# An attention, MoE, state-space and MoE kernel: the last loop weight pair's late steps, the rounds of quantized rows and the sums at the end rearranged

## The edit

- Pair 9's addition onto the grid, subtraction and restoring on GpSimd, its clip on VectorE and its transposes on TensorE move behind the scan: the two GpSimd steps behind the third normalization, the clip ahead of the fourth, the restoring behind pair 10's scaling, the transposes between the last gate and the ranks.
- The eight tiles are quantized in rounds of 2, 2, 2, 1, 1 and no longer 1, 2, 2, 2, 1. The products of the shared expert, which stood between the rounds, follow all of them.
- ScalarE places the row numbers right behind the scores, ahead of the shared expert's Silu.
- The additions onto the grid of the two late pairs go from GpSimd to VectorE, as do the subtractions of the last two units.
- The four shared sums are computed two and two ahead of the last two units' quantized rows, no longer behind them, in other PSUM banks.

Each hunk is shown with one line around its edits; the declaration of one semaphore is left out.

```diff
@@ -103,7 +103,7 @@
         up_g, up_v, pair_a = banks("up_g", [7, 6]), banks("up_v", [0, 2]), banks("pair_a", [4, 5])
-        last_v = banks("last_v", [0, 1, 2, 3])
+        last_v = banks("last_v", [1, 2, 3, 7])
         x = sb("x_rows", [P, TT, H])
@@ -253,7 +253,7 @@
-        XCHUNKS = [1] + [2] * ((TT - 2) // 2) + [1]
+        XCHUNKS = [2] * ((TT - 2) // 2) + [1, 1]
         assert sum(XCHUNKS) == TT
@@ -269,6 +269,7 @@
         NU = len(UNITS)
+        POOL_SUBS = NU - 2
         unit_pair = [sum(UNITS[:i]) for i in range(NU)]
@@ -364,6 +365,7 @@
         AFTER = 20
+        LOOP_LAST = PAIRS_W - WLATE - 1
         SLOTS_PE = (E0 + 1) * IC
@@ -387,7 +389,7 @@
-            return j < PAIRS_W - WLATE and begun(j) + WLAG < steps_before(k + 1)
+            return j < LOOP_LAST and begun(j) + WLAG < steps_before(k + 1)
@@ -707,9 +709,10 @@
                 s += 1
-            while done_w < PAIRS_W - WLATE:
-                weights_transposed(done_w, hid_a)
-                done_w += 1
+                if done_w < LOOP_LAST and begun(done_w) + WLAG < s:
+                    weights_transposed(done_w, hid_a)
+                    done_w += 1
+            assert done_w == LOOP_LAST
@@ -749,6 +752,7 @@
             mm.then_inc(late_v.filled, 1)
+            weights_transposed(LOOP_LAST, late_a)
             pe.wait_ge(hits_ready, 1)
@@ -813,6 +817,14 @@
+            def shared(b):
+                bank = last_v.take(pe, f"shared{b}")
+                for t in range(2):
+                    for k in range(HC):
+                        mm = nc.tensor.matmul(bank[:, t * H:(t + 1) * H], shT[:, k, (2 * b + t) * P:(2 * b + t + 1) * P],
+                                              swT[1][:, k, :], start=(k == 0), stop=(k == HC - 1))
+                mm.then_inc(last_v.filled, 1)
+
             rows_transposed(0)
@@ -825,20 +837,16 @@
                         weights_transposed(j, pair_a)
+                if k >= NU:
+                    pe.wait_ge(up_v.emptied, NU - 1)
+                    pe.wait_ge(up_g.emptied, len(up_g.turn) - 1)
+                    shared(2 * (k - NU))
+                    shared(2 * (k - NU) + 1)
                 if k >= 2:
...
                     up_values(k + 1)
-
-            pe.wait_ge(up_v.emptied, NU)
-            for b in range(B):
-                bank = last_v.take(pe, f"shared{b}")
-                for t in range(2):
-                    for k in range(HC):
-                        mm = nc.tensor.matmul(bank[:, t * H:(t + 1) * H], shT[:, k, (2 * b + t) * P:(2 * b + t + 1) * P],
-                                              swT[1][:, k, :], start=(k == 0), stop=(k == HC - 1))
-                mm.then_inc(last_v.filled, 1)
@@ -1015,7 +1023,7 @@
                 s += 1
-            while done_w < PAIRS_W - WLATE:
+            while done_w < LOOP_LAST:
                 take_w(done_w, hid_a)
@@ -1029,12 +1037,13 @@
             nc.scalar.activation(r8[1][:], r8[0][:], ACT.Exp, scale=-1.0).then_inc(score_ready, 1)
+            act.wait_ge(own_ready, 1)
+            act.wait_ge(wv_ready, PAIRS_W - 1)
+            nc.scalar.copy(xq[:, :, :, H:HR].bitcast(F32).rearrange("p t k o -> p (t k o)"), own_row[:]).then_inc(own_placed, 1)
+            take_w(LOOP_LAST, late_a)
             for c in range(HC):
...
                     nc.scalar.activation(shu[:, c, h * 512:(h + 1) * 512], empty(late_a, f"sh0{c}{h}"), ACT.Silu).then_inc(late_a.emptied, 1)
-            act.wait_ge(own_ready, 1)
-            act.wait_ge(wv_ready, PAIRS_W)
-            nc.scalar.copy(xq[:, :, :, H:HR].bitcast(F32).rearrange("p t k o -> p (t k o)"), own_row[:]).then_inc(own_placed, 1)
@@ -1330,7 +1339,7 @@
                 new, scaled, rounded = begins_at(s), begins_at(s - 1), begins_at(s - 3)
-                if rounded == PAIRS_W - WLATE - 1:
+                if rounded == LOOP_LAST:
                     rounded = None
@@ -1355,7 +1364,6 @@
                 if s == STEPS - 1:
-                    weight_clip(PAIRS_W - WLATE - 1)
                     normed()
@@ -1376,6 +1384,7 @@
             weight_scales(PAIRS_W - 2)
+            weight_clip(LOOP_LAST)
             normed()
@@ -1447,6 +1456,7 @@
             dve.wait_ge(wv_ready, PAIRS_W)
+            dve.wait_ge(wq_ready, LOOP_LAST + 1)
             for q, n in enumerate(XCHUNKS):
@@ -1470,15 +1480,18 @@
-                if q >= 2 * HC:
-                    continue
-                c, h = divmod(q, 2)
-                src = empty(late_v, f"sh2{c}{h}")
-                dve.wait_ge(late_a.emptied, late_a.count(f"sh0{c}{h}"))
-                v.tensor_tensor(shT[:, c, h * 512:(h + 1) * 512], src, shu[:, c, h * 512:(h + 1) * 512], ALU.mult).then_inc(late_v.emptied, 1)
-
-            weight_grids(PAIRS_W - 2)
-            weight_grids(PAIRS_W - 1)
+            for c in range(HC):
+                for h in range(2):
+                    src = empty(late_v, f"sh2{c}{h}")
+                    dve.wait_ge(late_a.emptied, late_a.count(f"sh0{c}{h}"))
+                    v.tensor_tensor(shT[:, c, h * 512:(h + 1) * 512], src, shu[:, c, h * 512:(h + 1) * 512], ALU.mult).then_inc(late_v.emptied, 1)
+
+            late = range(PAIRS_W - WLATE, PAIRS_W)
+            for j in late:
+                weight_grids(j)
+            for j in late:
+                dve.wait_ge(wm_ready, j + 1)
+                v.tensor_tensor(w_val[own(j)], w_val[own(j)], w_grid[own(j)], ALU.add).then_inc(late_on_grid, 1)
             weight_clip(PAIRS_W - 2)
@@ -1514,7 +1527,12 @@
                     dve.wait_ge(dstep, on_grid)
-                    v.scalar_tensor_tensor(wide_of(hsum[(i - 1) % 2], i - 1), values(i - 1), -QMAX, m, ALU.max, ALU.add).then_inc(up_v.emptied, 1)
+                    add = v.scalar_tensor_tensor(wide_of(hsum[(i - 1) % 2], i - 1), values(i - 1), -QMAX, m, ALU.max, ALU.add)
+                    add.then_inc(up_v.emptied, 1)
+                    if i - 1 >= POOL_SUBS:
+                        dve.wait_ge(hlow_ready, i - 1)
+                        dve.wait_ge(up_v.emptied, i)
+                        v.tensor_tensor(wide_of(hlow[(i - 1) % 2], i - 1), wide_of(hsum[(i - 1) % 2], i - 1), m, ALU.subtract).then_inc(hlow_ready, 1)
                 if new:
@@ -1626,17 +1644,22 @@
                                              in_offset=bass.IndirectOffsetOnAxis(ap=from_u[:, t:t + 1], axis=0)).then_inc(ld_got[t], 16)
+                    break
                 weight_on_grid(j)
...
                 weight_off_grid(j)
-                if j == PAIRS_W - WLATE - 1:
-                    inverse_root(2)
                 weight_restored(j)
+            inverse_root(2)
+            pool.wait_ge(tok_ready, 3 * TT)
+            weight_on_grid(LOOP_LAST)
+            weight_off_grid(LOOP_LAST)
             inverse_root(3)
             late = range(PAIRS_W - WLATE, PAIRS_W)
-            for j in late:
-                weight_scaled(j)
+            pool.wait_ge(tok_ready, 4 * TT)
+            weight_scaled(late[0])
+            weight_restored(LOOP_LAST)
+            weight_scaled(late[1])
@@ -1649,13 +1672,13 @@
             for j in late:
-                weight_on_grid(j)
+                pool.wait_ge(late_on_grid, j - late[0] + 1)
                 weight_off_grid(j)
             for i in range(NU + 1):
-                if i < NU:
+                if i < POOL_SUBS:
                     pool.wait_ge(up_v.emptied, i + 1)
```

More of the change, by code:

```diff
@@ L327, in xattn_moe_ssm_moe @@
         wscale_step, wgrid_step, wscale_ready, wv_ready, wm_ready, wr_ready, wq_ready = sem("wscale_step"), sem("wgrid_step"), sem("wscale_ready"), sem("wv_ready"), sem("wm_ready"), sem("wr_ready"), sem("wq_ready")
-        wclip_ready = sem("wclip_ready")
+        wclip_ready, late_on_grid = sem("wclip_ready"), sem("late_on_grid")
         sz_ready = sem("sz_ready")
```

## What the kernel has to compute

```python
x = x + _L0_xattn_ref(_layernorm(x), ctx_1024, ...)
x = x + _L0_ffn_ref(_layernorm(x), gate_weight, wi, wo)          # top-1, 8 experts
x = x + _L1_xattn_ref(ctx_1024, _layernorm(x), ...)              # scan of 16 states; y * silu(z)
x = x + _L1_ffn_ref(_layernorm(x), gate_w, w13, w2, sw1, sw2, sw3, expert_bias)

def mxfp8_qdq(x):                                                # blocks of 32
    amax = jnp.max(jnp.abs(xb), axis=-1, keepdims=True)
    scale = jnp.exp2(jnp.clip(jnp.floor(jnp.log2(amax)) - 8.0, -127.0, 127.0))
    q = jnp.clip(xb / scale, -448.0, 448.0).astype(jnp.float8_e4m3fn)
    return (q.astype(x.dtype) * scale).reshape(shp)

# _L1_ffn_ref
scores = jax.nn.sigmoid(xf @ gate_w.T)
_, sel = jax.lax.top_k(scores + expert_bias, 2)                  # 2 of 8 experts
routed = xf[order // 2] * ts_sorted[:, None]                     # sorted by expert
h13 = jax.lax.ragged_dot(mxfp8_qdq(routed), jnp.swapaxes(mxfp8_qdq(w13), 1, 2), counts)
h = jax.nn.silu(h1) * h3
routed_out = jax.lax.ragged_dot(mxfp8_qdq(h), jnp.swapaxes(mxfp8_qdq(w2), 1, 2), counts)
shared = jax.nn.silu(xf @ sw1.T) * (xf @ sw3.T) @ sw2.T
return shared + unsorted.sum(axis=1)
```

## The kernel as it stood

| what | value |
|---|---|
| median of 3 runs | 437.55 us (436.76 to 438.4) |
| profiled execution, its own time | 438.79 us |
| span of its profile | 437.0 us |
| VectorE busy | 361.7 us (83%) |
| TensorE (PE) busy | 286.3 us (66%) |
| GpSimd (POOL) busy | 196.9 us (45%) |
| ScalarE (ACT) busy | 174.1 us (40%) |
| single products into x_rows (L1323) from 258.44 us and from 260.70 us | 2.00 us, 0.46 us |
| the last scan step, 271.11 us, ends | 273.39 us |
| last read of the states (L1218) ends | 279.0 us |
| product that waits for the last transposed state (L1367) begins | 283.26 us |
| last normalization (L1113) begins | 291.70 us |
| values of the last gate reach VectorE (L1388) | 304.33 us |
| rounds of quantized rows on VectorE | 316.42 to 344.5 us |
| a product of the shared expert between the rounds (L1478) | 0.68 us |
| first matmul on routed rows (L774) | 352.53 us |
| last scatter of results issued | 422.51 us |

### Profiler output for the unedited kernel

The page is one execution under the profiler, slowest core; times in us unless marked ns, Lnnn a source line. Parts: engine busy times, 40 slices in busy tenths (PEclk is TensorE's granted clock), DMA queues, the critical chain, the costliest instruction groups (busy, mean ns, idle before and its releaser), DMA issues. The chain is left out here.

```text
span 437.0 us, 4967 instructions
## 1 busy us (share of the span) xinstructions
PE 286.3 (66%) x1662; PEld 220.6 (50%) x1662; DVE 361.7 (83%) x542; ACT 174.1 (40%) x268; POOL 196.9 (45%) x142
## 2 busy tenths in 40 slices
PE   4997986325969979988988523638780056554381
PEld 2554545114759969977987313538330044342260
DVE  0927769899999987998999999795899769999326
ACT  6532467160854474657566000514010036532310
POOL 5442454581334342424243871131017682588860
PEclk9999976555899998999999555555696559985568
DMA  7995200015104562557310310020001141011208
GB/s 179 363 316 66 96 2 0 25 60 187 43 27 145 213 218 84 174 202 265 98 50 24 120 48 0 2 72 0 1 6 48 43 109 38 14 48 58 72 7 285
DMA packets 37434, 41.61 MB, mean 95 GB/s; under 512 B 4328, under 2 KB 33057, under 8 KB 37410
## 3 DMA queue, kind: packets, MB, share of 16 engines
q1 hardware_dynamic: 34978, 36.04, 26.7%
q0 software_dynamic: 2432, 5.26, 3.6%
HBM read 31.83 MB, written 10.51 MB: 97 GB/s over the span
## 5 line engine op out<-in xcount | busy, mean ns | idle before, releaser
L1211 DVE TENSOR_TENSOR_SCAN early<-early 128x1024 f32<-128x1024 f32 x27 | 61.7, 2285 | 0.0
L571 PE MATMUL psum<-bc,sel 96*128 96x512 bf16 x64 | 27.9, 445 | 38.7 <-DVE early L1218 24.4
L659 PE MATMUL psum<-xdT,ring 128*128 128x160 f32 x256 | 45.7, 305 | 4.5 <-ACT hT L966 4.3
L672 PE MATMUL psum<-hT,ring 128*128 128x160 f32 x256 | 46.4, 308 | 2.6 <-ACT xdT L970 2.4
L1218 DVE TENSOR_TENSOR early<-psum,early 128x1024 f32<-128x1024 f32 x32 | 38.7, 1210 | 7.4 <-PE psum L580 6.6
L580 PE MATMUL psum<-identf,early 128*128 128x128 f32 x256 | 40.4, 310 | 5.9 <-DVE early L1218 5.9
L659 PEld LDWEIGHTS psum<-xdT,ring 128*128 128x128 f32 x256 | 39.7, 193 | 6.0 <-ACT hT L966 4.8
L580 PEld LDWEIGHTS psum<-identf,early 128*128 128x128 f32 x256 | 36.4, 163 | 10.5 <-DVE early L1218 6.3
L672 PEld LDWEIGHTS psum<-hT,ring 128*128 128x128 f32 x256 | 39.1, 195 | 3.9 <-ACT w13T L907 2.8
L1203 DVE TENSOR_TENSOR early<-psum,du 128x1024 f32<-128x1024 f32 x32 | 38.8, 1215 | 0.0
L895 ACT ACTIVATE early<-delta,aneg 128x510 f32<-128x510 f32 x54 | 34.4, 709 | 7.4 <-DVE spare L1313 7.3
(11 more groups left out here) (269 smaller groups left out, 694.3 us busy)
## 6 DMA issues: line engine op xcount, KB each, us to landing
ring<-in_L_ffn_wi_dram SPq DMA_DIRECT2D x8, 1024.0 KB, 8.5
ring<-in_L_ffn_wo_dram SPq DMA_DIRECT2D x8, 1024.0 KB, 5.7
wraw<-in_L_ffn_w_dram SPq DMA_DIRECT2D x7, 512.0 KB, 3.7
early<-in_L_ffn_w_dram SPq DMA_DIRECT2D x5, 512.0 KB, 3.5
ring<-chosen_out SPq DMA_DIRECT2D x8, 256.0 KB, 4.4
routed<-zeros SPq DMA_DIRECT2D x1, 1548.0 KB, 17.1
u<-routed SPq DMA_DIRECT2D x5, 258.0 KB, 3.1
dispatched<-zeros SPq DMA_DIRECT2D x1, 1280.0 KB, 14.3
```

Source lines behind the costliest of these rows:

```text
L571: nc.tensor.matmul(bank, sel[:, n if which == "B" else NS + n, :], bc3[:, h * HALF:(h + 1) * HALF], start=True, stop=True).then_inc(bc_v.f ...
L659: mm = nc.tensor.matmul(hidden.bank[:, j * CAP:(j + 1) * CAP], ring_wi[e % 2][:, c, i * P:(i + 1) * P], xdT[:, c, e * CAP:(e + 1) * CAP], ...
L672: mm = nc.tensor.matmul(outputs.bank[:, c * CAP:(c + 1) * CAP], ring_wo[e % 2][:, k, c * P:(c + 1) * P], hT[:, e % 2, k, :], start=(k == 0 ...
L1211: v.tensor_tensor_scan(flat(hst[s % 2]), flat(dA[s % NDA]), flat(dbu[s % 2]), 0.0, ALU.mult, ALU.add).then_inc(scan_done, 1)
```

## On the chip

Run time went down by 2.8%.

The changed kernel takes 424.58 us (median of 4 runs, 423.72 to 427.59), against 437.4 us for the kernel before beside it. The ratio is 0.972 with a 95% interval of 0.9675 to 0.977, so it is 12.8 us, or about 2.8%, faster. Its profiled execution was the longest of the four (427.59 us), with a span of 425.8 us against 437.0 us before.

What follows compares the result with a forecast made beforehand. From 254 us VectorE was taken to set the pace, with GpSimd in its way. 12 us before the units and 1 us in the drain gave 437.5 - 13 = 424.5 us, with 420 to 430 in 8 of 10 cases.

Steps and rivals of the forecast that it cites:

- the stage up to the rounds: From 254 us to the quantizing rounds: scan end, both normalizations and z's transposes together were to gain 8.5 us.
- GpSimd in VectorE's way: Scan end: products into x_rows wait beside GpSimd's grid addition and subtraction; moving these away takes off 2.4 + 1.5 = 3.9 us.
- The other explanation that it named: Products at 254.9 us waited for gathered rows, not GpSimd; part of the strongest way to slower, 440 us; slower given 0.02.
- The two normalizations and z: Behind the scan: 1.5 us off each normalization, 0.4 paid for the clip, z's last state sums about 2 us sooner.
- Scatters that follow the rounds: Routing: with row numbers sooner, scatters follow VectorE's rounds, two (2.5 us) behind the last; some 4 us gained.
- The late pairs' additions: Routing, before the units: these additions on VectorE meet GpSimd's subtractions, a charge of 0.5 us.
- The drain: Kernel's end: GpSimd loses subtractions, at most 3.4 us; shared sums ahead of transposes cost up to 7 us; 1 us gained.

Runs made afterwards that it cites:

- first profile: Changed kernel with all edits, run beside the kernel before: median 424.58 us, ratio 0.972; the profiled execution took 427.59 us.
- second profile: The same changed kernel run again, beside the kernel with only the shared sums put back: 425.75 us, ratio 0.9687 to the kernel before.

## Review

### Why the prediction was right, and which of its steps missed

**What made the kernel faster.** The main cause is that the last loop weight pair no longer works beside the end of the scan. With all its late steps put back and everything else as changed, the kernel took 434.44 us against 424.58, 8.8 us by the ratios, and its trace began the rounds of quantized rows 8.6 us later, counted in both from one scan step just ahead of the change (all differences between traces below are counted so). By the intervals of the traces, this divides into 4.0 us of products into x_rows, 1.6 us of the third normalization and 0.3 of the clip ahead of it, 1.5 us of z's transposes, and 1.5 us of the fourth normalization, less 0.3 for the clip that now stands ahead of that one.

**The time: forecast 424.5 us, measured 424.58.** The agreement is closer than the steps are. Ahead of the first product of the units the forecast had 8.5 us for the stage up to the rounds, 4 us for the scatters and a charge of 0.5 us for the late pairs' additions, 12 us in all. The traces of before and after show 8.9, 2.1 and nothing, 11.0 in all. That the time still came out so close is luck.

**GpSimd in VectorE's way: right.** The prediction took 3.9 us off because two products into x_rows took 3.28 us beside GpSimd's addition and 0.85 without it, and the next one 2.00 us beside its subtraction. With only GpSimd's two grid steps put back, the products read 3.28 and 2.00 us again and the last scan step came 3.96 us later. The other explanation that it named, that the products waited for gathered rows, fell with this, as the gathers had not moved. The Trainium skill, "SBUF — State Buffer", section "Who interferes with whom", says that a VectorE instruction with two SBUF inputs contends with a GpSimd instruction that reads SBUF, and that the pair of ports which the two engines share is an exclusive lock. The trace agrees: the products ended within 0.3 us of the end of GpSimd's steps, and products with one operand in PSUM, which run beside the moved grid steps in the changed kernel, kept their 0.7 us.

**The two normalizations and z: right in size, but not separate.** 1.5 us for each normalization was forecast. The third took 2.65 us and not 4.27, the fourth 2.66 and not 4.17. For z's transposes 2 us were forecast and 1.8 came against the kernel before (1.5 against the kernel with the pair put back). The sum of the three is right, but they cannot be had one by one. With the pair put back, z's transposes waited for its rescale, its transposes and ScalarE's copy of them until 276.61 us, 0.43 us behind the end of the third normalization. So that normalization's 1.6 us count only because the pair no longer stands ahead of z.

**Scatters that follow the rounds: the step that missed.** Row numbers placed sooner, a backlog of scatters gone and only two scatters (2.5 us) behind the last round were to give 4 us. From the start of the rounds to the first product of the units the stage gained 2.1 us (39.4 to 37.3 us). The long wait for row numbers, 23.25 us in the kernel before, was not what cost time at the end of the queue: by the fourth round GpSimd had caught up and waited 1.87 us for VectorE, at 340.65 us, with six scatters left. And the backlog stayed. In the kernel before and in the changed one alike, three scatters began behind the last round and the last of them ended 4.3 us behind it, not 2.5. The rounds now begin with the larger ones, so GpSimd waits for the third round (until 326.76 us, 0.58 us), has eight scatters left, and begins them 1.43 us apart on average, where 1.25 was assumed. What the stage gained is what VectorE's rounds gained: they end 2.2 us sooner behind their start (25.9 us against 28.1), without the four products of the shared expert between them.

Putting the old rounds, products and row numbers back alone costs 3.2 us and not 2.1. The difference stands in the last six scatters: one of them took 2.00 us and ran beside the first of VectorE's additions for the late pairs, which the kernel before does not have.

**The late pairs' additions: no cost here.** Half a microsecond was charged for VectorE's additions beside GpSimd's subtractions. In the changed kernel they begin at 338.39 us, just behind the end of the last scatter (338.13). VectorE ends the clip behind them at 345.08 us, and TensorE's values for the first unit, for which the first product waits too, end at 345.14, so nothing reaches the units.

**The drain: 1 us forecast, 0.6 and 1.3 us in the traces.** From the first product of the units to the end, the first profile of the changed kernel is 0.6 us shorter than that of the kernel before, the second 1.3 us. The forecast set 3.4 us of subtractions against the shared sums at half clock. The subtractions on VectorE are worth 2.0 to 2.4 us: with only the shared sums put at the end, the last scatter came 64.7 us behind the first unit's product, with the subtractions put back too 67.1, and in the kernel before 66.7. The shared sums ahead of the transposes take 1.8 us of this back in one profile of the changed kernel, where two of them took 5.61 us, and 0.5 in the other, where they took 4.25. In the times, the sums put at the end made no difference that the runs can show (424.76 us beside 425.75), and what the whole drain is worth by the times, 2.2 us, has intervals that overlap.

**How the parts add up.** Up to the first product of the units the change brings 11.0 us in the profiles of before and after. Undone alone, the pair's steps cost 8.5 us there and the rounds with the row numbers 2.9, so the two come to a little more than the whole. Behind that point the first profile of the changed kernel, its longest execution, gains only 0.6 us more, and 11.5 in all. Its second profile, with the gate's matmuls and the shared sums less slowed by the clock, gains 13.6 in all. The measured 12.8 us lies between the two.

**Still open:** what each of the three parts of the routing stage is worth alone; why the kernel with the drain put back needs 15.7 us from its last scatter to the end, where the others need 14.2 to 14.9; why the untouched part up to 250 us varies by up to 3.9 us; and what grants TensorE the full clock at the gate in some executions.

### What to carry to other kernels

Look for VectorE instructions that last exactly until a GpSimd instruction ends: their time is a wait inside a busy row, which no idle column shows, and here moving the GpSimd work to a stretch where VectorE had an operand in PSUM freed it. Before removing a queue's longest wait, look at its last one: here 23.25 us at the head of the scatters had been made up for by the fourth round, and the end was set by the round that GpSimd waited for last and by the scatters left behind it. And before comparing two profiles, count from a step just ahead of the change, and compare the same matmuls in both: two profiles of one kernel here ended 2.4 us apart (425.8 and 423.4 us), with 3.0 us of difference in one group of matmuls.

### What the runs showed of the hardware

- A VectorE tensor_scalar on 128x64 values took 1.64 us beside GpSimd's 1.91 us product, and 0.20 us without it, in two executions of one kernel. There the scores came 2.7 us sooner, and this took 1.4 us of it back. The Trainium skill, "SBUF — State Buffer", section "Who interferes with whom", counts tensor_scalar among the operations that can take the pair of ports shared with GpSimd; the two rows agree.
- VectorE's bn_stats on SBUF rows (0.41 us) right beside GpSimd's 2.20 us subtraction was not held up, while the product between two of them was (2.00 us).
- The same 32 matmuls of the gate took 6.83 us in four profiles and 3.72 to 3.98 us in four others, without an edit to them or to the 16 transposes right ahead of them. In two executions of one kernel the granted clock over them was 0.50 and 0.94 of 2.4 GHz, with those transposes at 0.50 in both.
- A GpSimd scatter of 128 rows was issued every 1.26 us where nothing slowed it (0.96 us and 0.30 between two). Beside VectorE's work on rows in SBUF single ones took up to 2.02 us.
